# Attention over batches: keys and queries formed transposed, a head's products summed by TensorE

### What does this kernel compute?

```python
def _L2_attn_ref(x, in_proj_weight, in_proj_bias, gamma, linear_alpha, linear_gamma, out_proj_weight, out_proj_bias):
    s, b, e = x.shape
    qkv = jnp.einsum('sbe,fe->sbf', x, in_proj_weight) + in_proj_bias
    qkv = qkv * gamma
    q, k, v = jnp.split(qkv, 3, axis=-1)
    ...
    q, k, v = (to_heads(q), to_heads(k), to_heads(v))
    q = q / jnp.sqrt(jnp.asarray(D, dtype=q.dtype))
    scores = jnp.einsum('bsd,btd->bst', q, k)
    causal = jnp.tril(jnp.ones((s, s), dtype=bool))
    scores = jnp.where(causal[None], scores, jnp.asarray(-jnp.inf, scores.dtype))
    attn = jax.nn.softmax(scores, axis=-1)
    out = jnp.einsum('bst,btd->bsd', attn, v)
    out = out.transpose(1, 0, 2).reshape(s, b, e)
    out = out * linear_alpha
    out = jnp.einsum('sbe,fe->sbf', out, out_proj_weight) + out_proj_bias
    out = out * linear_gamma
    return out
```

### Which lines change?

Keys and queries are formed with the weights stationary and the transposed rows moving: one matmul of 512 columns for a group, so that the features lie in the partitions. ScalarE copies the keys to SBUF and adds their bias, one value for each partition; VectorE adds that of the queries. VectorE multiplies as before, now from SBUF and into four buffers. The sum over a head is a matmul for each pair of a group's batch and an own batch: the block of products, 128 features x 128 positions, is stationary, and a matrix of heads, 128x16 of zeros and ones, moves. That is 16 matmuls for a group, into the two banks that later hold the attended values. VectorE adds the mask as it reads these banks. The biases are loaded as columns and no longer as rows.

```diff
+    bqk, gqk = given.sb("bqk", [D, 2]), given.sb("gqk", [D, 2])
...
-    q, v = s.sb("q", [T, OWN, D]), s.sb("v", [T, B, D])
-    products = s.lanes("products", [T, GR // 2, OWN, D])
+    q, v = s.sb("q", [D, OWN, T]), s.sb("v", [T, B, D])
+    products = s.lanes("products", [D, GR // 2, OWN, T], n=PL)
+    head, k = s.sb("head", [D, H]), s.lanes("k", [D, GR, T])
...
+    sums_ps = [bank[:, 0:2, :].rearrange("t j (i h) -> t (j i) h", h=H) for bank in (op, qp)]
...
+            def sum_heads(g):
+                if g == 0:
+                    pe.wait_ge(head_ready, 1)
+                if g >= 2:
+
+                    pe.wait_ge(kept, g - 1)
+                for two in range(2):
+                    pe.wait_ge(product, 2 * g + two + 1)
+                    for b in range(2):
+                        for a in range(OWN):
+                            last = pe.matmul(sums_ps[g % 2][:, (2 * two + b) * OWN + a, :], products[(2 * g + two) % PL][:, b, a, :], head[:],
+                                             start=True, stop=True)
+                    last.then_inc(summed, 1)
...
                 if g == 0:
-                    for b in range(OWN):
-                        last = pe.matmul(qp[:, b, :], xT[0][:, b * T:(b + 1) * T], w[:, 0, :], start=True, stop=True)
-                    last.then_inc(q_psum, 1)
+                    pe.matmul(qp[:].rearrange("t b d -> t (b d)"), w[:, 0, :], xT[0][:], start=True, stop=True).then_inc(q_psum, 1)
                 if g >= 2:
 
-                    pe.wait_ge(product, 2 * (g - 1))
-                pe.matmul(kp[g % 2][:], core.ones[0:1, :], brow[0:1, 1, :].unsqueeze(1).to_broadcast([1, GR, D]), start=True, stop=False,
-                          skip_group_check=True)
-                for b in range(GR):
-                    last = pe.matmul(kp[g % 2][:, b, :], xT[g % 2][:, b * T:(b + 1) * T], w[:, 1, :], start=False, stop=True,
-                                     skip_group_check=True)
-                last.then_inc(k_psum, 1)
+                    pe.wait_ge(k_ready, g - 1)
+                pe.matmul(kp[g % 2][:].rearrange("d b t -> d (b t)"), w[:, 1, :], xT[g % 2][:], start=True, stop=True).then_inc(k_psum, 1)
+                if g >= 1:
+                    sum_heads(g - 1)
...
+            sum_heads(GROUPS - 1)
+            pe.wait_ge(kept, GROUPS)
...
+                act.activation(k[g % 2][:], kp[g % 2][:], ACT.Identity, bias=bqk[:, 1:2]).then_inc(k_ready, 1)
...
-                dve.tensor_tensor(S[:, :, :, own], S[:, :, :, own], mask[:, :, own].unsqueeze(2).to_broadcast([T, OWN, H, GR]), ALU.add).then_inc(step, 1)
-                links[0] += 1
+                dve.tensor_tensor(S[:, :, :, own], sums_ps[g % 2].rearrange("t (b q) h -> t q h b", q=OWN),
+                                  mask[:, :, own].unsqueeze(2).to_broadcast([T, OWN, H, GR]), ALU.add).then_inc(kept, 1)
...
+            dve.tensor_reduce(head[:], core.ident[:].rearrange("p (h d) -> p h d", d=Dh), AX.X, ALU.add).then_inc(head_ready, 1)
...
-                    keys = kp[g % 2][:, 2 * two:2 * two + 2, :].unsqueeze(2).to_broadcast([T, 2, OWN, D])
-                    dve.tensor_tensor(products[two][:], keys, q[:].unsqueeze(1).to_broadcast([T, 2, OWN, D]), ALU.mult).then_inc(product, 1)
+                    keys = k[g % 2][:, 2 * two:2 * two + 2, :].unsqueeze(2).to_broadcast([D, 2, OWN, T])
+                    dve.tensor_tensor(products[(2 * g + two) % PL][:], keys, q[:].unsqueeze(1).to_broadcast([D, 2, OWN, T]), ALU.mult).then_inc(product, 1)
                 if g:
                     masked(g - 1)
-                for two in range(2):
-                    dve.wait_ge(product, 2 * g + two + 1)
-                    first = g * GR + 2 * two
-                    dve.tensor_reduce(S[:, :, :, first:first + 2].rearrange("t q h b -> t b (q h)"),
-                                      products[two][:].rearrange("t b q (h d) -> t b (q h) d", d=Dh), AX.X, ALU.add).then_inc(summed, 1)
```

More of the change, by code:

```diff
@@ L1917, in batch_axis_attention @@
     VL = 3
+    PL = 4
     scale = float(Dh) ** -0.5
@@ L1922, in batch_axis_attention @@
     loaded = given.tile
-    w, brow, grow = given.sb("w", [D, 3, D]), given.sb("brow", [T, 2, D]), given.sb("grow", [T, 3, D])
+    w, grow = given.sb("w", [D, 3, D]), given.sb("grow", [T, 3, D])
+    bqk, gqk = given.sb("bqk", [D, 2]), given.sb("gqk", [D, 2])
     for a, c in enumerate("qkv"):
@@ L1928, in batch_axis_attention @@
     for a, c in enumerate("qk"):
-        loads.append((brow[:, a, :], row_bc(I[f"L2_attn_b{c}"])))
+        loads.append((bqk[:, a:a + 1], col(I[f"L2_attn_b{c}"])))
+        loads.append((gqk[:, a:a + 1], col(I[f"L2_attn_gamma_{c}"])))
     bv, gv = loaded("bv", [D, 1], col(I["L2_attn_bv"])), loaded("gv", [D, 1], col(I["L2_attn_gamma_v"]))
@@ L1947, in batch_axis_attention @@
     tp = [s.psum(f"tp{k}", [128, GR * T]) for k in range(2)]
-    kp = [s.psum(f"kp{k}", [T, GR, D]) for k in range(2)]
+    kp = [s.psum(f"kp{k}", [D, GR, T]) for k in range(2)]
     vp = [s.psum(f"vp{k}", [T, GR, D]) for k in range(2)]
     qp, op = s.psum("qp", [T, OWN, D]), s.psum("op", [T, OWN, D])
+    sums_ps = [bank[:, 0:2, :].rearrange("t j (i h) -> t (j i) h", h=H) for bank in (op, qp)]
     attended, y_ps, turned_ps = (op[:, 0:2, :], vp[0][:, 0:2, :]), (qp[:, 0:2, :], vp[1][:, 0:2, :]), tp
-    (step, weights_ready, turned, xT_ready, k_psum, v_psum, v_read, q_psum, q_ready, product, summed, shifted, exps, weighed, added,
+    (step, k_ready, head_ready, kept, weights_ready, turned, xT_ready, k_psum, v_psum, v_read, q_psum, q_ready, product, summed, shifted, exps, weighed, added,
      o_psum, o_ready, oT_psum, oT_ready, y_psum, var_eps, rstd, done) = [
-        s.sem(n) for n in ("step weights_ready turned xT_ready k_psum v_psum v_read q_psum q_ready product summed shifted exps weighed added "
+        s.sem(n) for n in ("step k_ready head_ready kept weights_ready turned xT_ready k_psum v_psum v_read q_psum q_ready product summed shifted exps weighed added "
                            "o_psum o_ready oT_psum oT_ready y_psum var_eps rstd done").split()]
@@ L2044, in _, with copy_rows @@
         def _(act):
-            for g in range(GROUPS):
+            def copy_rows(g):
                 act.wait_ge(turned, g + 1)
@@ L2050, in _ @@
                 act.activation(xT[g % 2][:], tp[g % 2][:], ACT.Copy).then_inc(xT_ready, 1)
[L2051 to L2055, removed]
+            copy_rows(0)
+            act.wait_ge(weights_ready, 4)
+            for g in range(GROUPS):
+                if g + 1 < GROUPS:
+                    copy_rows(g + 1)
+                act.wait_ge(k_psum, g + 1)
+                if g >= 2:
+                    act.wait_ge(product, 2 * (g - 1))
+                act.activation(k[g % 2][:], kp[g % 2][:], ACT.Identity, bias=bqk[:, 1:2]).then_inc(k_ready, 1)
+                act.wait_ge(v_psum, g + 1)
+                act.activation(v[:, g * GR:(g + 1) * GR, :], vp[g % 2][:], ACT.Copy).then_inc(v_read, 1)
             for a in range(OWN):
@@ L2078, in masked @@
                 dve.wait_ge(summed, 2 * (g + 1))
-                dve.tensor_tensor(S[:, :, :, own], S[:, :, :, own], mask[:, :, own].unsqueeze(2).to_broadcast([T, OWN, H, GR]), ALU.add).then_inc(step, 1)
-                links[0] += 1
+                dve.tensor_tensor(S[:, :, :, own], sums_ps[g % 2].rearrange("t (b q) h -> t q h b", q=OWN),
+                                  mask[:, :, own].unsqueeze(2).to_broadcast([T, OWN, H, GR]), ALU.add).then_inc(kept, 1)
             given.wait(dve)
             dve.tensor_tensor(w[:], w[:], grow[:], ALU.mult).then_inc(weights_ready, 1)
-            dve.tensor_tensor(brow[:], brow[:], grow[:, 0:2, :], ALU.mult).then_inc(weights_ready, 1)
+            dve.tensor_tensor(bqk[:], bqk[:], gqk[:], ALU.mult).then_inc(weights_ready, 1)
             dve.tensor_tensor(bv[:], bv[:], gv[:], ALU.mult).then_inc(weights_ready, 1)
@@ L2088, in _ @@
             dve.tensor_scalar(wo[:], wo[:], alpha[:, 0:1], None, ALU.mult).then_inc(weights_ready, 1)
+            dve.tensor_reduce(head[:], core.ident[:].rearrange("p (h d) -> p h d", d=Dh), AX.X, ALU.add).then_inc(head_ready, 1)
             dve.wait_ge(weights_ready, 4)
             dve.wait_ge(q_psum, 1)
-            dve.tensor_tensor(q[:], qp[:], brow[:, 0, :].unsqueeze(1).to_broadcast([T, OWN, D]), ALU.add).then_inc(q_ready, 1)
+            dve.tensor_scalar(q[:], qp[:], bqk[:, 0:1], None, ALU.add).then_inc(q_ready, 1)
             dve.wait_ge(q_ready, 1)
             for g in range(GROUPS):
-                dve.wait_ge(k_psum, g + 1)
+                dve.wait_ge(k_ready, g + 1)
                 for two in range(2):
-                    if g:
-                        dve.wait_ge(summed, 2 * (g - 1) + two + 1)
-                    keys = kp[g % 2][:, 2 * two:2 * two + 2, :].unsqueeze(2).to_broadcast([T, 2, OWN, D])
```

(11 more changed lines are left out.)

### What does the profiler show before the change?

One profiled execution on the slowest core, in us unless ns is written; L12 is line 12 of the kernel. 1 busy time (PEld: TensorE's weight loads), 2 busy tenths in 40 slices (PEclk: granted clock), 3 DMA queues, 4 the chain that ended last, 5 costly groups with the idle time before them and its releaser, 6 DMA issues. The chain is left out here.

```text
span 1746.4 us, 35707 instructions; the slowest of 8 cores (1715.4 to 1746.4 us)
## 1 busy us (share of the span) xinstructions
PE 1297.1 (74%) x11964; PEld 1017.3 (58%) x11964; DVE 1162.2 (67%) x4111; ACT 865.0 (50%) x2515; POOL 801.4 (46%) x1198
## 2 busy tenths in 40 slices
PE   6878884767676784796756989759656768876878
PEld 5766673555555563794324777649645646665546
DVE  3568997999993787484994677567639544523532
ACT  3545554777772441464664788537411255222532
POOL 2789997666663651545432555546360010011100
PEclk9999996798986995798886999769858889867979
DMA  3000002340004001131024000042310300030000
GB/s 101 2 2 2 2 2 55 80 80 8 8 4 125 14 1 58 35 59 49 17 54 120 3 3 3 19 119 83 83 47 6 107 25 1 26 116 4 2 0 7
DMA packets 72565, 66.88 MB, mean 38 GB/s; under 512 B 15432, under 2 KB 65728, under 8 KB 71904
## 3 DMA queue, kind: packets, MB, share of 16 engines
q1 hardware_dynamic: 66784, 51.86, 11.1%
q0 software_dynamic: 5168, 11.87, 3.1%
q10 hardware_dynamic: 432, 0.86, 0.2%
HBM read 52.77 MB, written 11.80 MB: 37 GB/s over the span
## 5 line engine op out<-in xcount | busy, mean ns | idle before, releaser
L3865 DVE MATCH_REPLACE8 topk_W<-topk_m,topk_W 128x120 f32<-128x120 f32 x384 | 99.1, 276 | 0.0
L1830 DVE TENSOR_REDUCE L0self_mpad<-L0self_bank 128x8 f32<-128x1024 f32 x64 | 75.3, 1218 | 26.0 <-PE L0self_bank L1660 25.9
L3859 DVE MAX8 topk_m<-topk_W 128x8 f32<-128x120 f32 x384 | 80.4, 278 | 0.0
L1761 ACT ACTIVATE L0self_PT<-L0self_bank 128x1024 f32<-128x1024 f32 x64 | 62.1, 1021 | 34.7 <-PE L0self_bank L1673 34.7
L1344 ACT ACTIVATE L1x_PT<-L1x_bank,L1x_rn 120x1024 f32<-120x1024 f32 x64 | 71.1, 1111 | 14.7 <-PE L1x_bank L1242 14.7
L1660 PE MATMUL L0self_bank<-L0self_B,L0self_A 32*128 32x256 f32 x512 | 64.0, 423 | 10.4 <-ACT L0self_PT L1761 10.4
L3729 PE MATMUL topk_bank<-topk_diag,topk_P 128*120 128x128 f32 x256 | 42.9, 321 | 36.2 <-issue 28.9
L3686 POOL TENSOR_TENSOR topk_P<-topk_ex,topk_left 128x480 f32<-128x480 f32 x32 | 38.4, 1200 | 54.2 <-ACT topk_left L3789 54.1
L3729 PEld LDWEIGHTS topk_bank<-topk_diag,topk_P 128*120 128x120 f32 x256 | 36.5, 215 | 41.5 <-issue 41.4
L2567 POOL DMA_INDIRECT L0ffn_xb<-L0ffn_rows,L0ffn_source x39 | 41.2, 1056 | 40.8 <-DVE L0ffn_st L2833 16.7
L1660 PEld LDWEIGHTS L0self_bank<-L0self_B,L0self_A 32*128 32x128 f32 x512 | 46.7, 196 | 21.7 <-issue 17.1
(11 more groups left out here) (890 smaller groups left out, 4579.2 us busy)
## 6 DMA issues: line engine op xcount, KB each, us to landing
toeplitz<-s4d_kernel SPq DMA_DIRECT2D x8, 1024.0 KB, 8.6
L3experts_table<-in_L_experts SPq DMA_DIRECT2D x8, 514.5 KB, 8.9
soft_table<-in_L_experts SPq DMA_DIRECT2D x8, 514.0 KB, 8.8
L0ffn_W<-in_L_experts_w SPq DMA_DIRECT2D x1, 4096.0 KB
L1ffn_W<-in_L_experts_w SPq DMA_DIRECT2D x1, 4096.0 KB
L0ffn_finished<-L0ffn_z SPq DMA_DIRECT2D x9, 256.0 KB
L1ffn_finished<-L1ffn_z SPq DMA_DIRECT2D x9, 256.0 KB
L0ffn_rows<-X SPq DMA_DIRECT2D x1, 2048.0 KB, 9.1
```

The lines of the kernel that those rows point to most:

```text
L1761: act.activation(PTs[n % 2][:, own], scores[:, own, :].rearrange("k j (c t) -> k j c t", t=T), ACT.Exp, scale=-scale).then_inc(P_ready[hal ...
L1830: dve.tensor_reduce(mpad[n % 2][:, own, 0:4], scores[:, own, :].rearrange("t j (c k) -> t j c k", k=T), AX.X, ALU.max).then_inc(max_ready, 1)
L3859: dve.max(m8[n % 2][:, q, h, :], W[n % 2][:, h, :] if q else scores[:, h, :]).then_inc(R.sorted_, 1)
L3865: dve.match_replace(W[n % 2][:, h, :], m8[n % 2][:, q, h, :], W[n % 2][:, h, :] if q else scores[:, h, :], TAKEN).then_inc(R.taken, 1)
```

### How fast was the old version?

| | us |
|---|---|
| time, median of 3 runs | 1741.57 (1739.21 to 1742.34) |
| the profiled execution's own time | 1748.2 |
| its span, slowest core (7) | 1746.4 |
| spans of the other cores | 1715.4 to 1737.8 |
| busy in the span of core 7: TensorE, VectorE, ScalarE, GpSimd | 1297.1, 1162.2, 865.0, 801.4 |
| the first transposes of the stage on core 7 | at 1263.9 |
| the first and the last product of keys and queries on core 7 | at 1276.4 and 1330.2 |

### Did it help?

The kernel now needs 1.0% more time.

The changed kernel takes 1763.26 us (median of 4 runs, 1754.01 to 1769.62) where the kernel before takes 1741.95 us (1739.21 to 1747.52): 1.0105 times as long, 95% interval 1.0071 to 1.0138, or some 18 us. In some executions of any of these kernels the cores of one die are granted a lower clock and take some per cent longer; the ratios and intervals leave these out. The forecast was 1748.5 us and slower; the direction holds, the size does not, and the time lies above the range.

What follows compares the result with a forecast made beforehand. TensorE, at about 6.2 us a group, replaces VectorE (4.85 us) as the loop's bound: 39.2 us becomes 48.6 us, about 7.5 us added after earlier keys, perhaps 10 us with stalls, less 1 us warm; 1748.5 us, range 1742.5 to 1756.

Steps and rivals of the forecast that it cites:

- That TensorE becomes the bound: Loop over eight groups: TensorE needs about 6.2 us a group, VectorE about 2.8 us instead of 4.85 us.
- The price of a small matmul: Sums over a head: sixteen matmuls a group cost their weight loads, not the 16 columns, 3.6 to 3.9 us.
- The sum over the loop: First product or first keys to last mask: 39.2 us before, 48.6 us after, about 7.5 us added without stalls.
- At the full clock: Loop: after values of 1.8 us at the half clock, seven groups at TensorE's full clock take 42.8 us.
- The keys ready earlier: Start of the loop: without the bias the first keys are ready 2 us earlier.
- the weighted sums faster: Behind the loop: TensorE enters the weighted sums warm, which may save 1 us.
- The slowest core: Slowest core: TensorE stalls 11.6 us with no named releaser, may lose 10 us; the loss stands at the end.
- The other side of the forecast: Loop: sums overlap weight loads, sixteen take about 1 us, rows (5.4 us a group) bound; 1736.5 us; faster given 0.08.

### Why the direction was right and the size was wrong

**The main cause.** The change made TensorE the bound of the loop, and TensorE was then granted a clock of 0.65 in the mean, on core 0, although it was busy for 66.35 of 68.30 us; before, its clock was 0.84 in this loop and the loop took 39.6 us. Its sixteen matmuls for a group load 128x128 weights each and move 16 columns. With the same matmuls moving 128 columns, 112 of them zeros, the clock stayed at 1.00, the loop on core 0 shrank from 68.3 to 48.3 us, and the whole kernel took 1746.42 us, 0.9996 (0.9966 to 1.0026) of the kernel before. So the 18 us by which the changed kernel is slower come from the fall of the clock, and the clock falls with 16 moving columns and not with 128.

**That TensorE becomes the bound: right.** The prediction took VectorE's 4.85 us for a group as the bound before and forecast that TensorE would need about 6.2 us. With the wide matmuls, at the full clock, a group that did not wait for rows took 5.9 to 6.0 us on core 0, and TensorE was busy for 45.00 of the loop's 48.30 us.

**The price of a small matmul: right at the full clock.** Sixteen sums were to cost 3.6 to 3.9 us by the weight loads alone, whatever moves. At the full clock they cost 3.64 us with 16 columns (the changed kernel's first group) and 3.73 us with 128. The Trainium skill, "TensorE: Matmul & The Clock Gate", section "LDWEIGHTS (loading the stationary operand)", has a load's time follow from the columns of the weights, divided by 1.2 for nanoseconds; by that page's rule, as an estimate, 107 ns for 128 columns. The trace has 8 loads in 0.97 us at the full clock, 121 ns each, and 8 in 1.83 us at half the clock, 229 ns each; the measurement decides, and it lies above the estimate at both.

**The sum over the loop: near at the full clock, in part by luck, and only there.** It forecast 48.6 us from the first product to the last mask where the kernel before needed 39.2 us. With the wide matmuls, at the full clock, it was 48.3 us on core 0, against 39.6 us. That it came so near is in part luck: groups without a wait were some 0.2 us shorter than forecast, and TensorE waited 2.9 us for rows, which the sum did not have. In the changed kernel as it stands the loop was 68.3 us.

**"At the full clock": this is the step that failed.** The prediction priced all seven groups that follow the first (42.8 us) at the full clock and gave no reason why a TensorE without gaps should keep it. Measured on core 0, the granted clock was 0.65 over the loop, which adds 20 us to the 48.3 us at the full clock. The trace of the kernel before held the counterexample, in the very stage from which the price was read: the stage of the router's logits has matmuls with 8 moving columns. Its weight loads on the timeline, in the two batches behind the one that was read:

```profile
1114.15 1.42 PEld L1228 LDWEIGHTS L1x_bank<-L1x_wr,L1x_done_T 128*128 128x128 f32 x8
...
1117.41 1.78 PEld L1228 LDWEIGHTS L1x_bank<-L1x_wr,L1x_done_T 128*128 128x128 f32 x8 [1.20 <-ACT L1x_done_T L1390]
```

and the windows around them (stretch, length, busy of TensorE, its weight loads, VectorE, ScalarE, GpSimd, then the granted clock):

```profile
1108.00:1112.00 4.00, 2.53 (x17) 1.87 (x17) 2.84 (x13) 2.22 (x6) 2.38 (x2) 1.00 0.00 0
1112.00:1116.00 4.00, 4.00 (x33) 4.00 (x34) 2.43 (x11) 1.39 (x4) 3.23 (x7) 0.82 0.00 0
1116.00:1120.00 4.00, 3.20 (x15) 2.80 (x14) 2.56 (x10) 1.84 (x5) 2.24 (x5) 0.50 0.01 2
```

The first batches take 0.97 us, the later ones 1.42 and 1.78 us, and the clock falls within a stretch in which TensorE is busy for 4.00 of 4.00 us. The price of 0.97 us was read from the last batch ahead of the fall.

What the clock followed can be read in the changed loop on core 0, in the same view and then two lines of its timeline:

```profile
1283.00:1295.00 12.00, 12.00 (x51) 10.97 (x52) 2.79 (x3) 1.88 (x3) 8.84 (x9) 0.50 0.17 49
1296.00:1299.00 3.00, 3.00 (x28) 2.82 (x26) 1.91 (x2) 0.69 (x1) 2.19 (x3) 1.00 0.18 49
1300.00:1316.00 16.00, 16.00 (x65) 13.93 (x64) 3.21 (x4) 3.20 (x6) 7.04 (x13) 0.50 0.23 54
```

```profile
1285.49 6.85 PE L1997 MATMUL L2self_qp<-L2self_head,L2self_products 128*128 128x16 f32 x32
...
1300.06 1.83 PEld L2021 LDWEIGHTS L2self_vp<-L2self_w,L2self_xT 128*128 128x128 f32 x8
```

The sums that start at 1285.49 ran at half the clock and took 6.85 us. Behind them came the values, the transposes and the keys, with 128 and 512 moving columns, and the clock rose: the next sums, from 1296.17 on, took 4.11 us. Behind those, the weight loads of the values took 1.83 us, again at half the clock, where they take 0.97 us at the full clock. The Trainium skill says, in "TensorE: Matmul & The Clock Gate", section "Part 1: The HAM clock gate (the "warmup" mystery)", that "the default state is throttled, and activity releases the throttle". Taken as the profile's busy share, the activity would have kept this loop at the full clock and at some 48 us. The measurement decides against that reading: a busy share of 97% went with 0.65, and one of 93% (45.00 of 48.30 us) with 1.00, and the two differ in the columns that move past each load.

**The keys ready earlier, and the weighted sums faster: one right, one wrong.** Without the bias row the first keys were to be ready 2 us earlier. The first products start 10.8 us behind the first transposes on core 0, before 12.4 us, so 1.6 us for a forecast of 2. The part of the stage behind the loop was to save 1 us, because TensorE would enter the weighted sums at the full clock; it takes 41.1 us for 40.8 before. On core 0 the clock was at 0.50 for the first 10 us of that part in both kernels. With the wide matmuls the loop ended at the full clock, but TensorE then stood idle for 5.65 us until VectorE had the first weighted values, its clock was 0.50 from 1321.4 to 1328.1 us, and that part took 40.8 us as well.

**The slowest core: the loss at the full clock did not show in the kernel's time.** The prediction took 7.5 us on a core without stalls, or 10 us with them, straight to the end. At the full clock, with the wide matmuls, the fastest core was 7.2 us later than before (1724.9 against 1717.7 us, means over the executions compared), and the slowest was not (1743.5 against 1744.4 us). With the wide matmuls seven cores have loops within 47.1 to 49.5 us, the kernel before has 39.6 to 64.2 us in two traces, and the slowest core sets the time. On its slow cores the kernel before loses 7 to 24 us in this loop to waits of VectorE with no named releaser, which fits the slowest core being no later; no run took these waits out, so this is argued and not shown. Where they come from stays open. On core 7 in the second trace of the kernel before, TensorE meanwhile moves on a few passes at a time, with 0.5 to 3.9 us between them that end on nothing named, from 1286 to 1304 us, and GpSimd issues its indirect fetches of rows until 1302.3 us. Waits of 7 us or more in sum occur on 5 of 16 cores in two traces of the kernel before, on 3 of 16 in two of the changed kernel, on 1 of 8 with the wide matmuls and on none of 8 with two matmuls for a group; that is too few to say whether the change makes them rarer.

**The other side of the forecast** was that the sums overlap their weight loads and the arriving rows bound the loop, some 5 us faster. That did not happen: even at the full clock sixteen sums with 16 moving columns took 3.64 us and not 1 us. With two matmuls for a group instead of sixteen, fourteen sums left out, the loop was in fact bound by the rows: 39.8 to 42.5 us on all cores, and 92.8 us in the mean for the stage where the kernel before has 98.8. Against its cores 0 to 3, which have no long waits (92.8 to 95.9 us, 94.5 in the mean), that is 1.7 us, so the 5 us were too many for a core without stalls.

### What carries over to other kernels?

A reduction that VectorE does in 2.4 us is not free as matmuls: with the data as the stationary operand, each 128x128 fp32 block cost 0.23 us at the full clock with 16 moving columns as with 128, and 0.43 us at half the clock (6.85 us for sixteen). Before such a stream becomes the bound, look in the trace for a stage that already runs it and read the granted clock there over its whole length, not the duration of its first batches. Where the stream can't be avoided, more moving columns, even of zeros, can be the faster kernel: here 112 columns of zeros took 20 us off the loop.
